# Attention loop: the inverse norms as a power on GpSimd, the norm of q moved into the exponential's scale

### What is the reference?

```python
q = l2norm(q) * qs                    # per head: t / clip(norm(t), 1e-12)
k = l2norm(k) * ksc
q, k = rotary_xpos(q, k)              # 8 heads of 64
bq = q.reshape(b, h, w, 64, d) * 8.0  # windows of 64; keys: own and previous window
sim = jnp.einsum('bhwid,bhwjd->bhwij', bq, bk)
attn = jax.nn.softmax(jnp.where(mask, -big, sim), axis=-1)
out = jnp.einsum('bhwij,bhwjd->bhwid', attn, bv)
x = x + out @ wo                      # then a feed-forward part, for each of 2 layers
```

### What does the change do?

The logarithm and the exponential on ScalarE are replaced by a maximum and a power of -0.5 on GpSimd (`power`), in place of VectorE's `bounded`. q is no longer scaled by its inverse norm: the scores stay in units of unscaled q, and the inverse norm enters the exponential as its per-row scale; the maximum goes to a tile of its own (`mx`), and VectorE multiplies it by the inverse norm and by -1 into the bias (`minus_peak`). The sum of q moves from GpSimd to VectorE. The factor `RAISE` goes from the rotary tables. Some stages change their place in the turn: the projection and copy of v come one tile earlier and at the end of the turn, the weighted sum of v one tile earlier, `sums` one turn later and first in it.

```diff
 TINY = 2.0 ** -60
-RAISE = 2.0 ** 20
 LN_EXP, GELU = "natural_log_exp_and_others", "gelu_and_others"
...
     tabs = [np.cos(fr) * sc * 8.0, sign * np.sin(fr) * sc * 8.0, np.cos(fr) / sc, sign * np.sin(fr) / sc]
-    tabs = [t * RAISE ** 0.5 for t in tabs]
     out = np.stack(tabs).astype(np.float32)
...
         ve = sb("ve", [P, 2, HEADS, DH])
+        mx = sb("mx", [P, 2 * UH])
         nb = sb("nb", [P, TPB, 2 * UH])
...
             "h_in0", "h_in1", "y_in0", "y_in1", "ve0", "ve1", "hT_ps", "hT", "q_ps", "k_ps", "v_ps", "qs", "ks", "v",
-            "ss", "ssm", "lg", "rr", "qm", "qrot", "qn", "km", "ka", "krot", "qT_ps", "qT", "kT_ps", "kT", "s_ps", "nb",
+            "ss", "ssm", "rr", "qm", "qrot", "km", "ka", "krot", "qT_ps", "qT", "kT_ps", "kT", "s_ps", "mx", "nb",
             "pe", "po", "le", "lo", "ne", "no", "pe_ps", "po_ps", "pTe", "pTo", "o_ps", "oT", "w_ps", "yn",
...
-            def add_q(X):
-                if not X.live:
-                    return
-                pool.wait_ge(T["qm"], X.x + 1)
-                until(pool, T["qT_ps"], X.x - 1)
-                nc.gpsimd.tensor_tensor(qrot[:, X.t, :], m1q[:], m2q[:], ALU.add).then_inc(T["qrot"], 1)
-
-            def norm_q(X):
-                if not X.live:
-                    return
-                pool.wait_ge(T["qrot"], X.x + 1)
-                pool.wait_ge(T["rr"], X.x + 1)
-                q = qrot[:, X.t, :].rearrange("p (h d) -> p h d", d=DH)
-                nc.gpsimd.tensor_tensor(q, q, rr[:, 2 * X.p + X.t, 0:HEADS].unsqueeze(2).broadcast_to([P, HEADS, DH]),
-                                        ALU.mult).then_inc(T["qn"], 1)
+            def power(X):
+                if not X.live:
+                    return
+                r = 2 * X.p + X.t
+                pool.wait_ge(T["ss"], X.x + 1)
+                apart(pool)
+                nc.gpsimd.tensor_scalar(ss[:, r, :], ss[:, r, :], 1e-24, None, ALU.max).then_inc(T["ssm"], 1)
+                pool.wait_ge(T["ssm"], X.x + 1)
+                until(pool, T["po"], X.x - 3)
+                nc.gpsimd.tensor_tensor(rr[:, r, :], ss[:, r, :], half_neg[:], ALU.pow).then_inc(T["rr"], 1)
...
-            norm_q(Tile(l, i, p, s, 1))
+            power(Tile(l, i, p, s, 1))
             norm_k(Tile(l, i, p, s, 1))
...
             share(Tile(l, i, p, s, 2), 1)
-            add_q(Tile(l, i, p, s, 0))
...
                 for j in range(UH):
+                    h = 2 * j + e
                     a = nc.scalar.activation(pr[:, e, j, :], bank[e][:, j * P:(j + 1) * P], ACT.Exp,
-                                             bias=nb[:, X.t, UH * e + j:UH * e + j + 1], accum_out=ls[:, e, j:j + 1])
+                                             bias=nb[:, X.t, UH * e + j:UH * e + j + 1],
+                                             scale=rr[:, 2 * X.p + X.t, h:h + 1], accum_out=ls[:, e, j:j + 1])
                 a.then_inc(T[("pe", "po")[e]], 1)
-
-            def logarithm(X):
-                if not X.live:
-                    return
-                r = 2 * X.p + X.t
-                act.wait_ge(T["ssm"], X.x + 1)
-                until(act, T["krot"], X.x - 3)
-                nc.scalar.activation(rr[:, r, :], ss[:, r, :], ACT.Ln, scale=RAISE).then_inc(T["lg"], 1)
-
-            def root(X):
-                if not X.live:
-                    return
-                r = 2 * X.p + X.t
-                act.wait_ge(T["lg"], X.x + 1)
-                nc.scalar.activation(rr[:, r, :], rr[:, r, :], ACT.Exp, scale=-0.5).then_inc(T["rr"], 1)
...
+            turned_h(Tile(l, i, p, s, 0))
             weighed(Tile(l, i, p, s, 4))
-            values(Tile(l, i, p, s, 2))
-            turned_h(Tile(l, i, p, s, 0))
-            logarithm(Tile(l, i, p, s, 1))
-            root(Tile(l, i, p, s, 1))
             turned_even(Tile(l, i, p, s, 3))
...
             squares_k(Tile(l, i, p, s, 0))
+            values(Tile(l, i, p, s, 1))
...
                 dve.wait_ge(T["ks"], X.x + 1)
-                until(dve, T["lg"], X.x - 3)
+                until(dve, T["rr"], X.x - 3)
                 nc.vector.tensor_reduce(ss[:, 2 * X.p + X.t, :], sq[:].rearrange("p (h d) -> p h d", d=DH), AX.X,
...
                 dve.wait_ge(T["s_ps"], X.x + 1)
-                until(dve, T["po"], X.x - 1)
-                nc.vector.tensor_reduce(nb[:, X.t], psA[0].rearrange("p (j k) -> p j k", k=P), AX.X, ALU.max,
-                                        negate=True).then_inc(T["nb"], 1)
+                until(dve, T["nb"], X.x)
+                nc.vector.tensor_reduce(mx[:], psA[0].rearrange("p (j k) -> p j k", k=P), AX.X, ALU.max
+                                        ).then_inc(T["mx"], 1)
...
-            def bounded(X):
-                if not X.live:
-                    return
-                r = 2 * X.p + X.t
-                dve.wait_ge(T["ss"], X.x + 1)
-                nc.vector.tensor_scalar(ss[:, r, :], ss[:, r, :], 1e-24, None, ALU.max).then_inc(T["ssm"], 1)
+            def add_q(X):
+                if not X.live:
+                    return
+                dve.wait_ge(T["qm"], X.x + 1)
+                until(dve, T["qT_ps"], X.x - 1)
+                nc.vector.tensor_tensor(qrot[:, X.t, :], m1q[:], m2q[:], ALU.add).then_inc(T["qrot"], 1)
+
+            def minus_peak(X):
+                if not X.live:
+                    return
+                dve.wait_ge(T["mx"], X.x + 1)
+                until(dve, T["po"], X.x - 1)
+                nc.vector.scalar_tensor_tensor(
+                    out=nb[:, X.t].rearrange("p (e j) -> p e j", e=2), in0=mx[:].rearrange("p (e j) -> p e j", e=2),
+                    scalar=-1.0, in1=rr[:, 2 * X.p + X.t, 0:HEADS].rearrange("p (j e) -> p e j", e=2),
+                    op0=ALU.mult, op1=ALU.mult).then_inc(T["nb"], 1)
...
-            bounded(Tile(l, i, p, s, 1))
+            sums(Tile(l, i, p, s, 1))
             peak(Tile(l, i, p, s, 2))
+            minus_peak(Tile(l, i, p, s, 2))
+            add_q(Tile(l, i, p, s, 1))
             rotate_q(Tile(l, i, p, s, 0))
-            residual(Tile(l, i, p, s, 4))
             swapped_k(Tile(l, i, p, s, 0))
...
             straight_k(Tile(l, i, p, s, 0))
+            residual(Tile(l, i, p, s, 4))
             turned_q(Tile(l, i, p, s, 1))
+            add_k(Tile(l, i, p, s, 0))
             inverse(Tile(l, i, p, s, 2), 1)
-            add_k(Tile(l, i, p, s, 0))
-            sums(Tile(l, i, p, s, 0))
...
                     return
-                pe.wait_ge(T["qn"], X.x + 1)
+                pe.wait_ge(T["qrot"], X.x + 1)
                 until(pe, T["pTe"], X.x - 1)
...
             turn_h(Tile(l, i, p, s, 0))
-            project_v(Tile(l, i, p, s, 2))
-            weigh(Tile(l, i, p, s, 4))
             scores(Tile(l, i, p, s, 2))
...
             project_q(Tile(l, i, p, s, 0))
-            out_project(Tile(l, i, p, s, 4))
             project_k(Tile(l, i, p, s, 0))
             turn_q(Tile(l, i, p, s, 1))
+            out_project(Tile(l, i, p, s, 4))
+            weigh(Tile(l, i, p, s, 3))
             turn_k(Tile(l, i, p, s, 1))
+            project_v(Tile(l, i, p, s, 1))
```

### What did one profiled run look like?

How to read it: one execution, slowest core, us unless ns; L and a number is a source line. 1 busy time by engine, 2 the same in 40 slices (tenths; PEclk the granted TensorE clock), 3 DMA queues, 4 the chain that set the end, 5 groups by cost and what they waited for, 6 DMA issues and landing times.

```text
span 1613.2 us, 54623 instructions
## 1 busy us (share of the span) xinstructions
PE 1557.8 (97%) x18117; PEld 1089.6 (68%) x18117; DVE 1400.0 (87%) x3124; ACT 1187.4 (74%) x3812; POOL 1099.2 (68%) x1145
## 2 busy tenths in 40 slices
PE   6999999799999999999989999999999999998997
PEld 4677666467777777777756656777777777775664
DVE  4899999899999899999877769999999999987996
ACT  4888888488888888888832238888888888883221
POOL 2799898687777777777733327777777777774664
PEclk9999999899999999999999999999999999999999
DMA  3222221121111111111233321111111111123443
GB/s 118 75 60 62 65 65 50 47 55 43 46 36 45 46 36 49 36 46 44 53 80 93 91 56 36 46 46 37 48 36 46 45 36 49 36 65 79 120 121 85
DMA packets 201099, 93.81 MB, mean 58 GB/s; under 512 B 82578, under 2 KB 192060, under 8 KB 201020
## 3 DMA queue, kind: packets, MB, share of 16 engines
q1 hardware_dynamic: 201020, 92.80, 21.8%
HBM read 50.74 MB, written 25.23 MB: 47 GB/s over the span
## 4 chain that ended last, share of the span: by engine, by line
ACT 35%; PE 31%; DVE 16%; issue 12%; POOL 4%; DVEq 0%; ACTq 0%; DMA 0%; SPq 0%; POOLq 0%
ACT pr L920 19%; DVE ss L975 9%; PE banks L1385 5%; PE banks L1400 5%; PE banks L1390 5%; DVE ss L998 4%; ACT sq L870 4%; ACT kT L944 3%; ACT sq L905 3%; PE banks L622 2%; ACT pT L898 2%; PE banks L580 2%; ACT rr L930 2%; PE banks L560 2%; PE banks L609 2%
## 5 line engine op out<-in xcount | busy, mean ns | idle before, releaser
L838 POOL TENSOR_TENSOR pr<-pr,rl 128x512 f32<-128x512 f32 x256 | 313.8, 1226 | 175.1 <-DVE rl L967 175.0
L920 ACT ACTIVATE pr<-banks,nb 128x128 f32<-128x128 f32 x1024 | 369.1, 400 | 1.8 <-DVE nb L983 1.8
L920 ACT ACTIVATION_READ_ACCUMULATOR pr<-banks,nb 128x1 f32 x1024 | 245.0, 239 | 0.0
L1301 ACT ACTIVATE f_g<-banks,b_s 128x512 f32<-128x512 f32 (+1 forms) x96 | 65.9, 686 | 200.8 <-PE banks L1385 190.6
L820 POOL TENSOR_TENSOR qrot<-qrot,rr 128x512 f32<-128x512 f32 x128 | 133.6, 1044 | 91.3 <-ACT rr L937 91.3
L975 DVE TENSOR_REDUCE ss<-sq 128x16 f32<-128x1024 f32 x128 | 156.1, 1220 | 41.5 <-ACT sq L870 40.4
L1158 PEld LDWEIGHTS banks<-wo_s,oT 128*128 128x128 f32 x1024 | 133.8, 192 | 59.0 <-issue 57.4
L812 POOL TENSOR_TENSOR qrot<-m1q,m2q 128x512 f32<-128x512 f32 x128 | 162.6, 1270 | 11.0 <-DVE m2q L743 11.0
L983 DVE TENSOR_REDUCE nb<-banks 128x8 f32<-128x1024 f32 x128 | 155.0, 1211 | 4.7 <-PE banks L1107 4.7
L1175 PEld LDWEIGHTS banks<-pT,vt 128*64 128x64 f32 x3072 | 116.8, 138 | 47.3 <-issue 47.0
L1053 PE MATMUL banks<-ident,pr 128*128 128x128 f32 x1024 | 140.2, 280 | 4.5 <-POOL pr L838 4.5
(11 more groups left out here) (126 smaller groups left out, 4137.9 us busy)
## 6 DMA issues: line engine op xcount, KB each, us to landing
ve<-vt SPq DMA_DIRECT2D x128, 128.0 KB, 2.2
hs<-y_d SPq DMA_DIRECT2D x128, 64.0 KB, 2.0
yt<-y_d SPq DMA_DIRECT2D x64, 128.0 KB, 2.1
y_d<-yn SPq DMA_DIRECT2D x64, 128.0 KB, 2.0
f_h<-y_d SPq DMA_DIRECT2D x128, 64.0 KB, 2.0
f_y<-y_d SPq DMA_DIRECT2D x64, 128.0 KB, 2.2
xa<-in_L_attn_x SPq DMA_DIRECT2D x32, 128.0 KB, 2.2
xr<-in_L_attn_x SPq DMA_DIRECT2D x32, 128.0 KB, 2.4
```

The source lines that it names most:

```text
L838: nc.gpsimd.tensor_tensor(pr[:, e], pr[:, e], rl[:, e].unsqueeze(2).broadcast_to([P, UH, P]), ALU.mult).then_inc(T[("ne", "no")[e]], 1)
L920: a = nc.scalar.activation(pr[:, e, j, :], bank[e][:, j * P:(j + 1) * P], ACT.Exp, bias=nb[:, X.t, UH * e + j:UH * e + j + 1], accum_out=l ...
```

### What were the times without the change?

| | value |
|---|---|
| median of 3 runs | 1615.44 us (1615.03 to 1615.59) |
| profiled execution: time, span | 1615.03 us, 1613.2 us |
| busy over the span | PE 1557.8, PEld 1089.6, DVE 1400.0, ACT 1187.4, POOL 1099.2 us |
| busy in the window 500 to 600 us, inside the first attention loop | PE 100.00, PEld 73.36, DVE 90.24, ACT 88.31, POOL 74.02 us |
| chain that ended last, by engine | ACT 35%, PE 31%, DVE 16%, issue 12%, POOL 4% |

### What was predicted before the run?

The prediction took the loop through GpSimd's power, 7.95 us against the old turn of 7.82, as the bound: some 0.1 us more in each of about 132 turns, +13 us, and a longer fill; it forecast 1628 us, range 1588 to 1672.

### Faster or slower?

The kernel now needs 3.2% more time.

The kernel after takes 1666.95 us (median of 4 runs, 1666.07 to 1667.32) against 1615.24 us before, a ratio of 1.0319 (95% interval 1.0302 to 1.0337): slower by 51.7 us. The direction was forecast, the size was 13 us. The profiled execution has a span of 1662.4 us.

The account below looks back on a forecast made before the run.

Parts of the forecast that it names:

- the fill: At the start of the two attention loops: filling them was to take longer, with no size given.
- the sum: The prediction's reckoning for the attention loops: some 0.1 us more in each of about 132 turns, +13 us.
- the power's loop: In the attention loops, sum, maximum, GpSimd's power, then scaling, turning, copy and square of k: 7.95 us a turn.
- the other loop: In the attention loops, sum, peak, multiply, eight exponentials, copy and square: about 7.5 us a turn.
- No engine is full there: In the attention loops of the kernel before: the order of work, not a full engine, sets the 7.82 us turn.
- The forecast for the other side: In the attention loops: a far cheaper 16-column power would leave 7.6 us a turn, about 1589 us.
- VectorE's load: VectorE's work in one attention turn: 7.06 us before, about 7.3 to 7.6 us after, close to the turn.

### Why the prediction had the direction right and the size wrong

**The main cause.** The kernel is slower by 51.7 us (1666.95 against 1615.24 us) because two loops that close once in every turn of the attention, one tile of 128 tokens, are now both longer than the old turn of 7.80 us, and because each of the two attention loops fills more slowly. The first goes through VectorE and ScalarE, whose exponentials now take their scale from a tile. It sets the turn, 8.13 us. The second goes through GpSimd's power, and it holds the turn at 8.05 us when the first is made shorter. With the exponentials freed of their scale the kernel took 1653.6 us, 13 us less. With the power replaced by a multiply instead, and GpSimd's scaling of k held back so that it doesn't collide with VectorE, it took 1656.2 us, 11 us less, nearly all of it in the fill, as the turn stayed at 8.14 us. With both it took 1629.1 us, 38 us less. Some 13.5 us of loss are left in the two attention loops of that run (984.2 against 970.7 us), where TensorE sets the turn.

**Where the sum failed.** The prediction took the power's loop as the longest, 0.1 us a turn above the old turn, +13 us, and the other loop as 0.45 us shorter. Measured were 0.31 us a turn, 39.3 us in the two attention loops, and 9.9 us around them. Three of its terms failed: the loop with the exponentials, the power's loop, and the fill.

**The scale from a tile, left out of the sum.** The prediction took the exponentials at their old time and gave the loop through VectorE and ScalarE (sum, maximum, multiply, eight exponentials, copy, square) about 7.5 us. In the trace after it takes 8.10 us in one turn, 8.13 us on average, and it, not the power's loop, is the one that binds. This fails in two ways. First, ScalarE's exponentials start 0.437 us apart on average instead of 0.345. Given to the kernel before alone, with a tile of ones, such a scale cost 94.1 us (1708.52 us in one run against 1614.41 us): 0.09 us for each of the eight exponentials in a turn. The page of the profile already hints at it: ScalarE lost two functions of about 0.22 us in each turn and is yet busy for 1250.6 instead of 1187.4 us; with the scale taken away it is busy for 1171.5 us. The Trainium skill, "ScalarE: Activation LUTs", section "What ACT_TABLE_LOAD costs", says that each [128,1] pointer operand adds about 93 ns to an ACTIVATE; the runs here agree with 0.09 us. Second, the loop runs through other work than was listed. The square of q on ScalarE waits for VectorE's rotation of q, and this now stands behind the sum of q, which came over from GpSimd. So the first four exponentials lie beside VectorE's work and cost nothing, and only the last four lie on the loop: 4 x 0.09 = 0.36 us of the 8.10. By estimate that leaves 7.74 us even without the scale; no run shows this loop alone, as another path held the turn in each.

**The power's loop, 0.1 us short where 0.1 us was the whole effect.** The power was estimated at 2.95 us by a line through its times for 2 and 4 columns; it takes 2.93 us. Its loop was put at 7.95 us. With the exponentials freed of their scale it sets the turn, at 8.05 us, 0.25 us above the old turn and not 0.1. What was short is mainly the way from VectorE to GpSimd: from the start of the sum of squares to the start of GpSimd's maximum pass 1.41 us in a turn of the trace after (552.26 to 553.67 us), where 1.25 us had been put. So this loop and the fill alone make the kernel slower by 38 us (1653.6 us; 28.8 us in the attention loops, 9.5 us around them). The scaled exponentials, whose loop is some 0.1 us longer still, add only the last 13 us. The direction rests on a mechanism that the runs bear out, but on a thin margin: the sum's error was as large as the difference that it forecast.

**The fill, named but not priced.** The prediction spoke of a longer fill without a term for it. Around the attention loops the kernel lost 9.9 us, and with a multiply in place of the power 8.2 us of them came back. The 13 us of the sum stood for the turns alone.

**"No engine is full there", not borne out.** The table of the kernel before has TensorE busy for 100.00 of 100 us (the ends of its matmuls are modelled). With both causes taken away, at 1629.1 us, it is so again, the turn stopped at 7.93 us, and the chain of waits of that stretch is TensorE's own sequence without a gap. The forecast for the other side, 7.6 us a turn and 1589 us, was therefore out of reach with TensorE's stages in this order, even with a cheap power. Whether the new place of TensorE's stages makes its sequence longer than the old turn of 7.80 us was not tried, and stays open. VectorE's load, put at 7.3 to 7.6 us a turn (the prediction's own terms add up to 7.4 to 7.7), came to 7.5 us (91.78 of 100 us busy) and set nothing.

### What carries over to other kernels?

An operand's kind is part of an instruction's price: a scale from a tile in place of a constant is paid in each of many short ScalarE instructions, so multiply it (here 0.09 us) by their count before calling the fusion free. Where a sum forecasts a difference of 0.1 us, the hand-overs between engines, of 0.1 to 0.2 us each, belong in it. Where several loops of a pipeline have almost the same length, write down each with every wait in it, TensorE's sequence too; taking away one cause then buys only the distance to the next (13 us for the scale; for the power 11 us, nearly all of it fill and none in the turns; but 38 us together). And a faster engine may start its next operation beside another engine's short one: look for what its wait had kept apart.

### What did the runs show of the hardware that was not expected?

A VectorE multiply of 128 x 8 with both inputs in SBUF went from 0.17 to 0.86 us when GpSimd's 1.04 us multiply of 128 x 512 had started 0.20 us earlier, and both ended within 0.02 us. With GpSimd's multiply held until later, it was 0.17 us again, and the kernel took 1656.2 instead of 1743.8 us. The Trainium skill, "SBUF — State Buffer", section "Who interferes with whom", calls the port pair that VectorE and GpSimd share an exclusive lock; the two ends agree with that. But beside GpSimd's power of 2.92 us, which had started 0.56 us earlier, the same multiply took 0.17 us, and VectorE's addition of 128 x 512 behind it 0.69 us, as with GpSimd idle. So not every GpSimd instruction that reads SBUF holds VectorE up for its whole length; here the measurement decides.
